# Second layer of a gated cross-attention block: three chunks of low halves in one VectorE instruction, behind the halves of the shift

## The chip, the cores and the metric

The kernel runs on all 8 cores of one Trainium2 chip. Each core is given all the inputs and computes 2 of the 16 batches of the result; the cores don't talk to each other. The metric is the device time in microseconds (us) of the slowest core. PE is TensorE, DVE is VectorE, ACT is ScalarE, POOL is GpSimd and SP is SyncE.

## The reference, cut to what matters

Two layers, each a cross-attention and a feed-forward part with experts, both gated by a tanh. The change touches the cross-attention of the second layer alone: 16 heads of size 8, 56 queries and 1500 keys for each batch.

```python
def _L1_xattn_ref(q, k, v, mask, w_q, w_k, w_v, w_o):
    ...
    scores = jnp.einsum('bhqd,bhkd->bhqk', query, key_) / jnp.sqrt(jnp.asarray(D_K, dtype=query.dtype))
    scores = jnp.where(mask == 0, jnp.asarray(NEG, dtype=scores.dtype), scores)
    attn = jax.nn.softmax(scores, axis=-1)
    out = jnp.einsum('bhqk,bhkd->bhqd', attn, value)
    out = out.transpose(0, 2, 1, 3).reshape(B, -1, H * D_K)
    return out @ w_o.T
...
x = x + jnp.tanh(g_xattn[1]) * _L1_xattn_ref(_layernorm(x, axis=-1), ctx_1024, ctx_1024, mask_1x1xSxS2_ik0, ...)
x = x + jnp.tanh(g_ffn[1]) * _L1_ffn_ref(_layernorm(x, axis=-1), L1_ffn_Wr, L1_ffn_W1, L1_ffn_W2)
```

## The kernel before

The first layer fills some 600 us. It is not touched. The second layer's attention is a loop over `STEPS1` = 16 steps, `tau` = 0 to 15: two batches of 8 pairs of heads. A step's tile has `R1` = 112 rows (a pair of heads by 56 queries), and its 1500 keys lie in 12 chunks of 125 (`KC`, `KP`). Softmax runs as follows.

1. PE computes the scores of tile tau, rows by keys, into three banks of PSUM (`tile_scores`, L907, 3 matmuls of 500 keys).
2. DVE takes the row maxima of them in `maxima`: one reduction over the first two banks (L1574), one over the third (L1577). The second signals `b_m`, which says that the three banks may be written again. It then joins the two into minus the maximum (L1583, one element per row) and splits this number into two bf16 halves, `mh` (L1589 and L1590), which signals `b_h`.
3. PE transposes `mh` (`shift`, L914), and ACT copies it into the row of the queries that shifts the scores (L1213).
4. PE computes the scores a second time, now keys by rows and shifted, in three groups of 4 chunks (L969), and ACT takes the exponential of each group (L1243), which signals `b_E`. The result, `p_f`, is float32 in SBUF.
5. The product with the values uses `p_f` in two bf16 halves. The high half is a view of `p_f`. The low half, `p_l` = `p_f` minus its high half, is computed chunk by chunk: POOL takes chunks 0 to 3, 4 to 7 and 8 in three instructions (L577, signal `b_lo`; 448, 448 and 112 elements for each of 125 partitions), and DVE takes chunks 9 to 11 (`low_part`, L1280, signal `b_lo_d`). Both operands of these subtractions lie in SBUF.
6. PE multiplies (`tile_outputs`, L929): 12 matmuls with the high halves, then 12 with the low halves. Ahead of the low matmul of a chunk it waits for the signal of the instruction that made it.

Each engine runs its own list in order, and the steps overlap by this list. In step tau, PE runs, for tau from 2 to 13: `tile_scores(tau + 2)` once `b_m` says that the maxima of tile tau + 1 are taken; the first 8 matmuls of L969 for tile tau; `shift(tau + 1)`, which waits for `b_h`; the last 4 of L969; and `tile_outputs(tau - 1)`. Steps 14 and 15 have matmuls that merge the outputs of the first batch (`merge_outputs`, L939) and no new scores; step 15 has no shift either. DVE's list has `maxima(tau + 2, tau)` for tau from 0 to 13: the maxima and halves of tile tau + 2 and, between them, the low halves of tile tau. For tau = 14 and 15 only the low halves are left.

In `maxima` as it stands, DVE's order is: reduction L1574, reduction L1577, low halves of chunks 9 and 10 (224 elements), L1583, low halves of chunk 11 (112 elements), L1589, L1590. `vector_lows(tau)` gives the chunks of each instruction and the number of exponentials of the step that must be done ahead of it; `pool_lows(tau)` does so for POOL.

Of the kernel before, what the change touches and what calls it, by code (L numbers as in the profile page):

```python
# [84 lines left out]
STEPS1 = OWN_B * T1  # L85
# [32 lines left out]
def flamingo(nc, x_T, x_rows, ctx_rows, ctx_T, w_fold, small_d, mask_d, earlier_d, W1_d, W2_d, w_l1, V1_d, V2_d, out):  # L118
    stack = ExitStack()
    with stack:  # L120
# [5 lines left out]
        def sem(name):  # L126
            if name not in sems:
                sems[name] = stack.enter_context(nc.semaphore(name))
            return sems[name]
# [125 lines left out]
        def bank(k, n=512, p=P):  # L255
            return ps[0:p, k * 512:k * 512 + n]
# [41 lines left out]
        def high(v):  # L298

            return v.bitcast(BF16).rearrange("p (n two) -> p n two", two=2)[:, :, 1]  # L300
# [47 lines left out]
        def pool_lows(tau):  # L348

            return ((0, 4, 1), (4, 8, 2), (8, 9, 3)) if tau < STEPS1 - 1 else ((0, 4, 1),)  # L350

        def vector_lows(tau):

            return ((9, 11, 3), (11, 12, 3)) if tau < STEPS1 - 1 else ((4, 6, 2), (6, 8, 2), (8, 10, 3), (10, 12, 3))

        def load_cT(issuer, b, k):
            part = slice(LOW_T * k, LOW_T * (k + 1))
# [235 lines left out]
        def _(pe):  # L593
# [322 lines left out]
            def tile_outputs(tau):  # L916
                j, b = tau % T1, tau // T1
                if tau:
                    pe.wait_ge(sem("b_ev"), tau)
                for a in range(2):  # L920
                    if a == 0:
                        pe.wait_ge(sem("b_E"), 3 * tau + 3)
                    for k in range(KC):
                        for ready, before, lows in (("b_lo", 3, pool_lows(tau)), ("b_lo_d", 2, vector_lows(tau))):
                            for i, (first, _, _) in enumerate(lows):
                                if a and k == first:
                                    pe.wait_ge(sem(ready), before * tau + i + 1)
                        part = slice(R1 * k, R1 * (k + 1))
                        last = pe.matmul(bank(6, R1, VW), vals[b][:, k, j, 0:VW],  # L929
                                         p_l[:, tau % 2, part] if a else high(p_f[:, tau % 2, part]),  # L930
                                         start=a + k == 0, stop=a + k == KC)
                last.then_inc(sem("b_O"), 1)
# [22 lines left out]
            for tau in range(STEPS1):  # L955
# [22 lines left out]
                if tau == 0:  # L978
                    pe.wait_ge(sem("v_ones"), OWN_B)
                else:  # L980
                    tile_outputs(tau - 1)
# [8 lines left out]
            for kind in (1, 0):  # L990
                merge_outputs(OWN_B - 1, kind, range(3))
            tile_outputs(STEPS1 - 1)
            for kind in (1, 0):
                merge_outputs(OWN_B - 1, kind, range(3, 4))
# [268 lines left out]
        def _(dve):  # L1263
            chain = [0]

            def link(ins):

                chain[0] += 1
                ins.then_inc(sem("dve_chain"), 1)
                dve.wait_ge(sem("dve_chain"), chain[0])  # L1270

            def mark(ins):

                chain[0] += 1
                ins.then_inc(sem("dve_chain"), 1)
                return chain[0]

            def minus(dst, src, hi, scale=None):
                if scale is None:
                    return dve.tensor_tensor(dst, src, hi, ALU.subtract)  # L1280
                return dve.scalar_tensor_tensor(dst, src, scale, hi, ALU.mult, ALU.subtract)
# [203 lines left out]
            for g in range(1 - LEAD, TILES + 1):  # L1485
                if g >= 1:
                    scale_outputs(g - 1)
                tau = g + LEAD - 2
# [82 lines left out]
            def maxima(tau, low=None):  # L1571

                dve.wait_ge(sem("b_Sq"), 2 * tau + 1)
                dve.tensor_reduce(mx[0:R1, 0:1], ps[0:R1, 0:1024].rearrange("p (j k) -> p j k", k=512)[:, :, 0:BANKK],  # L1574
                                  mybir.AxisListType.XY, ALU.max)
                dve.wait_ge(sem("b_Sq"), 2 * tau + 2)
                dve.reduce_max(mx[0:R1, 1:2], bank(2, BANKK, R1), AX).then_inc(sem("b_m"), 1)  # L1577
                if low == 0:
                    dve.wait_ge(sem("kv_lo"), 12)
                if low is not None:  # L1580
                    low_part(low, vector_lows(low)[0])
                dve.wait_ge(sem("b_m"), tau + 1)
                max_done = mark(dve.tensor_scalar(mx[0:R1, 2:3], mx[0:R1, 0:1], mx[0:R1, 1:2], -1.0, ALU.max, ALU.mult))  # L1583
                if low is not None:
                    low_part(low, vector_lows(low)[1])
                if tau >= 2:
                    dve.wait_ge(sem("b_shT"), tau - 1)
                dve.wait_ge(sem("dve_chain"), max_done)
                link(dve.tensor_copy(mh[:, tau % 2, 0:1], mx[0:R1, 2:3]))  # L1589
                dve.tensor_tensor(mh[:, tau % 2, 1:2], mx[0:R1, 2:3], mh[:, tau % 2, 0:1], ALU.subtract).then_inc(sem("b_h"), 1)  # L1590

            def low_part(tau, chunks):
                first, end, thirds = chunks
                dve.wait_ge(sem("b_E"), 3 * tau + thirds)
                part = slice(R1 * first, R1 * end)
                minus(p_l[:, tau % 2, part], p_f[:, tau % 2, part], high(p_f[:, tau % 2, part])).then_inc(sem("b_lo_d"), 1)
# [6 lines left out]
            for k in range(2):  # L1603
                query_tiles_low(k)
            maxima(0)
            for k in range(2, T1 // 2):
                query_tiles_low(k)
            maxima(1)
            for tau in range(STEPS1):
                j, b = tau % T1, tau // T1  # L1610
                if tau + 2 < STEPS1:
                    maxima(tau + 2, tau)
                else:
                    for chunks in vector_lows(tau):
                        low_part(tau, chunks)
                if j == MERGE[1] + 1 and b:
                    scale_outputs(b - 1)
# [124 lines left out]
```

## Time and profile before

| what | value |
|---|---|
| time, median of 3 runs | 709.11 us (707.43 to 709.17) |
| profiled execution | 708.35 us |
| its span on the slowest core (core 2) | 706.4 us |
| spans of the other cores | 698.2 to 705.0 us |
| busy over the span: PE, DVE, ACT, POOL | 92%, 65%, 68%, 71% |
| the loop of the second layer on core 2, first scores to the last product with the values | 614.0 to 677.7 us |

The time of a run is taken around the program, and the span runs from the first to the last instruction of one core; in the profiled execution the first is 1.95 us longer. Busy shares are averages over stages with different limits, so the stage of the change has to be read by itself. In rows of the timeline, a name such as L1280 is the line of the code, the shape is partitions by elements, and two starts on one engine are at times closer together than the first one's duration, because instructions without a wait between them overlap.

### The profile page before, as it was taken

Reading aid. Unit: us, or ns where it says so; the run is one execution under the profiler, and the core shown is the slowest. Engines: PE = TensorE matmul, PEld = TensorE weight load, DVE = VectorE, ACT = ScalarE, POOL = GpSimd, SP = SyncE. Lnnn points to the kernel's source line nnn. Section 1 sums busy time; section 2 is a strip of 40 time slices with the busy share of each in tenths; the row PEclk is TensorE's granted clock in tenths of the full one; section 3 lists DMA queues with packets and bytes.
Section 4 is the critical chain, followed back from the end, with each engine's and each line's share of the span. In section 5 each row is a group of like instructions: output and inputs, shape, how many; then the busy total and the mean of one; then the engine's idle time right before and its main releaser. Section 6 shows DMA issues by size and latency. Waiting matters only on the chain.

```text
span 706.4 us, 16862 instructions; the slowest of 8 cores (698.2 to 706.4 us)
## 1 busy us (share of the span) xinstructions
PE 647.7 (92%) x6787; PEld 489.2 (69%) x6787; DVE 460.6 (65%) x896; ACT 477.8 (68%) x642; POOL 504.9 (71%) x333
## 2 busy tenths in 40 slices
PE   4898999999999999999998799999999778499977
PEld 4455677777777687777766577777776758367876
DVE  4687566666666656647788366556667667599843
ACT  3697577777777657767867577577768686546541
POOL 6489589889887787996887699699977232258700
PEclk9999899999999999999999999999999899679988
DMA  8579699999999899999999999999998827910000
GB/s 246 170 157 203 144 235 223 258 205 245 217 216 215 203 217 206 250 197 225 208 199 226 219 233 248 193 262 214 225 225 184 185 96 147 199 51 2 2 1 4
DMA packets 370221, 129.96 MB, mean 184 GB/s; under 512 B 353776, under 2 KB 360032, under 8 KB 369760
## 3 DMA queue, kind: packets, MB, share of 16 engines
q1 hardware_dynamic: 358048, 107.12, 79.1%
q10 hardware_dynamic: 12096, 21.77, 10.6%
q8 instruction: 54, 0.88, 0.6%
q14 instruction: 23, 0.19, 0.1%
HBM read 39.12 MB, written 1.65 MB: 58 GB/s over the span
## 4 chain that ended last, share of the span: by engine, by line
PE 44%; issue 20%; POOL 13%; DMA 10%; DVE 7%; ACT 3%; SPq 2%; POOLq 0%; DVEq 0%; ACTq 0%
PE ps L723 14%; PE ps L582 5%; PE ps L584 5%; PE ps L583 5%; POOL W L546 3%; PE ps L929 3%; DMA queries_outputs<-k_rows 3%; POOL work L546 3%; POOL third_probabilities L546 3%; POOL context_rows_low L512 2%; DMA W<-third_probabilities 2%; POOL context_T_low L503 2%; DMA W<-W 2%; PE ps L969 2%; PE ps L907 2%
## 5 line engine op out<-in xcount | busy, mean ns | idle before, releaser
L1416 DVE TENSOR_REDUCE tile_score_maxima<-ps 128x1 f32<-128x1500 f32 x112 | 192.5, 1718 | 145.5 <-PE ps L584 145.5
L723 PE MATMUL ps<-context_rows,W 128*128 128x128 bf16 (+1 forms) x2688 | 255.1, 222 | 7.1 <-DMA W<-third_probabilities 3.6
L723 PEld LDWEIGHTS ps<-context_rows,W 128*128 128x128 bf16 (+1 forms) x2688 | 213.9, 97 | 14.5 <-issue 6.3
L723 PE MATMUL ps<-context_rows_low,W 128*128 128x128 bf16 x1344 | 168.3, 220 | 0.0
L1081 ACT ACTIVATE work<-ps,minus_maxima 128x1500 f32<-128x1500 f32 x75 | 113.3, 1511 | 68.6 <-DVE minus_maxima L1423 68.6
L546 POOL TENSOR_TENSOR work<-work 128x1500 bf16<-128x1500 f32 x38 | 116.1, 3057 | 37.1 <-ACT work L1091 31.5
L546 POOL TENSOR_TENSOR third_probabilities<-third_probabilities 128x1500 bf16<-128x1500 f32 x37 | 112.5, 3042 | 36.6 <-ACT third_probabilities L1091 33.9
L723 PEld LDWEIGHTS ps<-context_rows_low,W 128*128 128x128 bf16 x1344 | 131.7, 98 | 6.3 <-issue 1.6
L582 PE MATMUL ps<-context_T,queries_outputs 128*128 128x500 bf16 x336 | 128.6, 383 | 1.8 <-DVE rcol L1480 1.6
L546 POOL TENSOR_TENSOR W<-work,x_rows 128x1500 bf16<-128x1500 f32 x37 | 112.7, 3047 | 22.0 <-ACT x_rows L1091 19.3
L584 PE MATMUL ps<-context_T,queries_outputs 128*128 128x500 bf16 x336 | 128.5, 382 | 0.0
L583 PE MATMUL ps<-context_T_low,queries_outputs 128*128 128x500 bf16 x336 | 125.0, 372 | 0.0
L1081 ACT ACTIVATE third_probabilities<-ps,minus_maxima 128x1500 f32<-128x1500 f32 x37 | 55.9, 1511 | 33.4 <-DVE minus_maxima L1423 33.4
L584 PEld LDWEIGHTS ps<-context_T,queries_outputs 128*128 128x128 bf16 x336 | 32.3, 96 | 41.9
L577 POOL TENSOR_TENSOR work<-work 125x448 bf16<-125x448 f32 (+1 forms) x46 | 39.0, 872 | 27.5 <-ACT work L1243 27.5
L1091 ACT ACTIVATE third_probabilities<-third_probabilities 128x1500 bf16<-128x1500 f32 x37 | 53.8, 1453 | 5.7 <-DMA W<-third_probabilities 4.6
L1091 ACT ACTIVATE work<-work 128x1500 bf16<-128x1500 f32 x38 | 55.2, 1453 | 3.5 <-DMA W<-work 2.3
L1091 ACT ACTIVATE x_rows<-work 128x1500 bf16<-128x1500 f32 x37 | 53.8, 1454 | 1.8 <-DMA W<-x_rows 0.6
L582 PEld LDWEIGHTS ps<-context_T,queries_outputs 128*128 128x128 bf16 x336 | 32.6, 97 | 28.4 <-DVE queries_outputs L1360 1.9
L1411 DVE TENSOR_SCALAR outputs_scaled<-ps,reciprocal_sums 128x128 f32<-128x128 f32 x112 | 38.0, 340 | 21.8 <-PE ps L723 21.2
L583 PEld LDWEIGHTS ps<-context_T_low,queries_outputs 128*128 128x128 bf16 x336 | 32.5, 97 | 27.9
L512 POOL TENSOR_TENSOR context_rows_low<-context_rows 128x512 bf16<-128x512 f32 x48 | 51.4, 1073 | 0.2 <-POOL stacked_query_weights L527 0.2
(286 smaller groups left out, 966.8 us busy)
## 6 DMA issues: line engine op xcount, KB each, us to landing
context_rows<-in_ctx_rows ACTq DMA_DIRECT2D x42, 256.0 KB, 3.9
context_T<-in_ctx_T ACTq DMA_DIRECT2D x42, 250.0 KB, 4.2
W<-in_W SPq DMA_DIRECT2D x3, 768.0 KB, 5.3
queries_outputs<-k_rows SPq DMA_DIRECT2D x6, 375.0 KB, 13.1
M_N_split<-in_V SPq DMA_DIRECT2D x1, 2048.0 KB, 24.8
context_rows<-in_ctx_rows SPq DMA_DIRECT2D x6, 256.0 KB, 7.6
context_T<-in_ctx_T SPq DMA_DIRECT2D x6, 250.0 KB, 7.0
W<-in_W SPq DMA_DIRECT2D x5, 256.0 KB, 4.4
```

The costliest lines, as they stand in the source:

```text
L512: pool.tensor_tensor(cx_part(b % 2, 1, part), cx_float(b % 2)[:, part], cx_part(b % 2, 0, part), ALU.subtract).then_inc(sem("cx_lo"), 1)
L546: pool.tensor_tensor(lo, prob_f[tau % RING], hi, ALU.subtract).then_inc(sem("p_lo"), 1)
L577: pool.tensor_tensor(p_l[:, tau % 2, part], p_f[:, tau % 2, part], high(p_f[:, tau % 2, part]), ALU.subtract).then_inc(sem("b_lo"), 1)
L582: pe.matmul(dst, w(0), m(0), start=start, stop=False, skip_group_check=True)
L583: pe.matmul(dst, w(0), m(1), start=False, stop=False, skip_group_check=True)
L584: return pe.matmul(dst, w(1), m(0), start=False, stop=stop, skip_group_check=True)
L723: last = pe.matmul(outputs_of(tau), v[0:n, a, c, :], cx_part(b % 2, low, slice(C * c, C * (c + 1)))[0:n], start=a + c + low == 0, stop=a = ...
L929: last = pe.matmul(bank(6, R1, VW), vals[b][:, k, j, 0:VW], p_l[:, tau % 2, part] if a else high(p_f[:, tau % 2, part]), start=a + k == 0, ...
L1081: act.activation(prob_f[tau % RING].rearrange("p (j k) -> p j k", k=BANKK), scores_of(tau), ACT.Exp, bias=m_neg[:, tau % 4:tau % 4 + 1], a ...
L1091: act.activation(prob_rows[tau % RING][0][:, 0:NK], prob_f[tau % RING], ACT.Copy).then_inc(sem("p_hi"), 1)
L1411: dve.tensor_scalar(o_n[:, tau % 4, :], outputs_of(tau), rden[:, tau % 8:tau % 8 + 1], None, ALU.mult).then_inc(sem("pv_out"), 1)
L1416: dve.tensor_reduce(m_raw[:, tau % 4:tau % 4 + 1], scores_of(tau), mybir.AxisListType.XY, ALU.max, negate=True).then_inc(sem("m_raw"), 1)
```

## The change

The low halves of DVE's three chunks become one instruction of 336 elements, for tau from 0 to 14, and in `maxima` this instruction comes last, behind L1589 and L1590. PE counts the signals of DVE's low halves accordingly: one for each of these steps in place of two. For tau = 15, DVE's four instructions stay as they are.

```diff
         def vector_lows(tau):
-            return ((9, 11, 3), (11, 12, 3)) if tau < STEPS1 - 1 else ((4, 6, 2), (6, 8, 2), (8, 10, 3), (10, 12, 3))
+            return ((9, 12, 3),) if tau < STEPS1 - 1 else ((4, 6, 2), (6, 8, 2), (8, 10, 3), (10, 12, 3))
...
-                        for ready, before, lows in (("b_lo", 3, pool_lows(tau)), ("b_lo_d", 2, vector_lows(tau))):
+                        for ready, before, lows in (("b_lo", 3, pool_lows(tau)), ("b_lo_d", 1, vector_lows(tau))):
...
                 dve.reduce_max(mx[0:R1, 1:2], bank(2, BANKK, R1), AX).then_inc(sem("b_m"), 1)
-                if low == 0:
-                    dve.wait_ge(sem("kv_lo"), 12)
-                if low is not None:
-                    low_part(low, vector_lows(low)[0])
                 dve.wait_ge(sem("b_m"), tau + 1)
                 max_done = mark(dve.tensor_scalar(mx[0:R1, 2:3], mx[0:R1, 0:1], mx[0:R1, 1:2], -1.0, ALU.max, ALU.mult))
-                if low is not None:
-                    low_part(low, vector_lows(low)[1])
                 if tau >= 2:
                     dve.wait_ge(sem("b_shT"), tau - 1)
                 dve.wait_ge(sem("dve_chain"), max_done)
                 link(dve.tensor_copy(mh[:, tau % 2, 0:1], mx[0:R1, 2:3]))
                 dve.tensor_tensor(mh[:, tau % 2, 1:2], mx[0:R1, 2:3], mh[:, tau % 2, 0:1], ALU.subtract).then_inc(sem("b_h"), 1)
+                if low == 0:
+                    dve.wait_ge(sem("kv_lo"), 12)
+                if low is not None:
+                    low_part(low, vector_lows(low)[0])
```

## Rows read from the trace of the kernel before

**Rows 1.** The head of the profile's page.

```profile
span 706.4 us, 16862 instructions; the slowest of 8 cores (698.2 to 706.4 us)
```

**Rows 2.** The chain that ended last, steps 2 and 7 (start us, us, what).

```profile
627.66 0.77 PE ps L907 x3
...
628.88 0.14 PE ps L914
...
630.69 0.77 PE ps L907 x3
...
643.26 0.77 PE ps L907 x3
...
644.48 0.08 issue
644.56 0.21 PE ps L914
...
646.43 0.77 PE ps L907 x3
```

**Rows 3.** Timeline, starts of tile scores in step 4 and of step 14's merge.

```profile
633.66 0.84 PE L907 MATMUL ps<-queries_outputs,stacked_queries 107*112 107x500 bf16 x3
...
665.41 1.99 PE L939 MATMUL ps<-sq,pick 128*128 128x56 f32 x16
```

**Rows 4.** Timeline of one step in the steady state (start us, us, engine, line).

```profile
641.74 2.65 POOL L577 TENSOR_TENSOR work<-work 125x448 bf16<-125x448 f32 x3 [0.53 <-ACT work L1243]
...
642.26 0.67 DVE L1577 TENSOR_REDUCE mx<-ps 112x1 f32<-112x500 f32 x1
...
642.85 0.38 DVE L1280 TENSOR_TENSOR work<-work 125x224 bf16<-125x224 f32 x1
643.15 0.20 DVE L1583 TENSOR_SCALAR mx<-mx 112x1 f32<-112x1 f32 x1
...
643.19 0.84 PE L907 MATMUL ps<-queries_outputs,stacked_queries 107*112 107x500 bf16 x3
643.27 0.88 DVE L1280 TENSOR_TENSOR work<-work 125x112 bf16<-125x112 f32 x1
...
644.25 0.16 DVE L1590 TENSOR_TENSOR minus_max_halves<-mx,minus_max_halves 112x1 bf16<-112x1 f32 x1
...
644.33 1.19 DVE L1574 TENSOR_REDUCE mx<-ps 112x1 f32<-112x1000 f32 x1
```

**Rows 5.** Timeline of the same step, POOL's second instruction by itself.

```profile
642.63 1.39 POOL L577 TENSOR_TENSOR work<-work 125x448 bf16<-125x448 f32 x1
```

**Rows 6.** Groups of 633 to 661 us by shape (count, busy us, mean ns).

```profile
L1280 DVE TENSOR_TENSOR work<-work 125x112 bf16<-125x112 f32 x9 | 7.9, 880 | 0.0
```

**Rows 7.** Timeline of steps 0 to 2.

```profile
620.26 0.67 DVE L1577 TENSOR_REDUCE mx<-ps 112x1 f32<-112x500 f32 x1
620.85 2.15 POOL L577 TENSOR_TENSOR work<-work 125x448 bf16<-125x448 f32 x3 [13.88 <-ACT work L1243]
620.97 0.21 DVE L1583 TENSOR_SCALAR mx<-mx 112x1 f32<-112x1 f32 x1
...
621.21 0.16 DVE L1589 CAST minus_max_halves<-mx 112x1 bf16<-112x1 f32 x1
621.40 0.40 DVE L1590 TENSOR_TENSOR minus_max_halves<-mx,minus_max_halves 112x1 bf16<-112x1 f32 x1
...
624.40 2.15 POOL L577 TENSOR_TENSOR work<-work 125x448 bf16<-125x448 f32 x3 [1.40 <-ACT work L1243]
...
624.60 0.75 DVE L1590 TENSOR_TENSOR minus_max_halves<-mx,minus_max_halves 112x1 bf16<-112x1 f32 x1
...
627.59 0.84 PE L907 MATMUL ps<-queries_outputs,stacked_queries 107*112 107x500 bf16 x3
627.59 0.27 DVE L1280 TENSOR_TENSOR work<-work 125x112 bf16<-125x112 f32 x1
...
628.26 1.20 DVE L1574 TENSOR_REDUCE mx<-ps 112x1 f32<-112x1000 f32 x1
```

## The prediction

> **What bounds the kernel now.** I read the page first. Its head gives the span of the profiled execution, 706.4 us [rows 1], and the groups of the page with the most time lie in the first layer, which the change leaves alone. So the question is what one step of the second layer's loop costs, and which engine sets it. The next view was the chain that ended last. Through the whole loop it runs over PE: scores, second scores, shift, product with the values. Step 2 and step 7 of it look alike but for one place [rows 2]. In step 2 the transpose of the shift follows the matmuls ahead of it at once and takes 0.14 us of the chain. In step 7 there are 0.08 us of issue, in which PE waits, and then 0.21 us, the transpose no longer being overlapped with what is ahead of it. Together that is 0.15 us more, and the step's length says the same: 630.69 - 627.66 = 3.03 us against 646.43 - 643.26 = 3.17 us [rows 2].
>
> Then I read the timeline, to see how many steps are long. Step 4 begins at 633.66 and the merge of step 14 at 665.41 [rows 3]. These are ten steps, 4 to 13, of 31.75 / 10 = 3.175 us each. Steps 2 and 3 are of the short kind. The other seven cores show the same two lengths.
>
> Who is late in the long steps? The signal that PE's transpose waits for is that of L1590, and DVE has no gap in such a step: its instructions follow each other from L1577 to the next L1574 [rows 4]. One of them is out of line. The low halves of one chunk, 112 elements, take 0.88 us, while those of two chunks, 224 elements, take 0.38 [rows 4], and the same 112 elements took 0.27 in step 2, when POOL was idle [rows 7]. All nine of the stretch have a mean of 880 ns [rows 6]. So 0.61 us of it is a wait, and POOL's rows show for what. POOL's second instruction begins at 642.63 and takes 1.39 us [rows 5], where its first took 642.63 - 641.74 = 0.89 [rows 4, 5]. DVE's 224 elements came in at 642.85 and went through unhindered, POOL lost 0.50 us, and DVE's next subtraction was in turn let in only at 643.27 + 0.61 = 643.88, shortly before POOL's end at 644.02. The first steps show the same with L1590 itself. It takes 0.16 us otherwise [rows 4], but 0.40 and 0.75 beside POOL [rows 7]. In both cases it got in 0.79 us after POOL's row began (621.64 - 620.85, 625.19 - 624.40). L1583 and L1589, which read one operand, took no longer beside POOL (0.21 and 0.16) [rows 7]. So two subtractions on DVE and POOL, each with two operands in SBUF, exclude each other, and one that comes about 0.2 us after POOL's row starts may still be the first.
>
> The long step is therefore a loop over four engines. PE's second scores release ACT, ACT releases POOL, POOL's second instruction (made longer by DVE's first subtraction) holds DVE's second one, behind it come L1589 and L1590, and PE's transpose waits for L1590.
>
> **The change part by part.** All times here are counted from the start of a PE step.
>
> *Joining the instructions.* From 0.27 us for 112 elements and 0.38 for 224 [rows 4, 7] a further chunk costs 0.11, so 336 elements should take 0.49 us in place of 0.38 + 0.27 = 0.65. Rows begin about 0.08 us before the end of the one ahead where nothing is waited for (L1590 ends at 644.41, L1574 starts at 644.33), so it costs the queue 0.41. No row has 336 elements. As bounds I take 0.38 (no more than 224 elements) and 1.10 (0.49 and the wait of 0.61 which the present instruction shows).
>
> *Moving L1583, L1589 and L1590 ahead of it.* Now they follow the reduction directly and with their own dependences bare: from the end of L1577 to L1583 0.04 us, then 0.24 to L1589 and 0.19 to L1590 [rows 7]. DVE's cycle without any hold-up is then 1.11 (L1574, 1.19 less the overlap) + 0.67 (L1577) + 0.04 + 0.24 + 0.19 + 0.08 + 0.41 = 2.74 us. That is below PE's 3.03, so there are 0.29 us to spare. The overlap that the two subtractions gave to these small dependences is lost. It costs nothing as long as DVE has slack; without that cover it would be about 0.3 us a step.
>
> *The new hold-up.* POOL's first instruction begins 641.74 - (643.19 - 3.175) = 1.73 us into the step, and its second at 2.62. DVE's L1574 can't start before 0.67 (628.26 - 627.59) [rows 7], so L1590 is there at 0.67 + 1.11 + 0.67 + 0.04 + 0.24 + 0.19 = 2.92 at the earliest, 0.30 behind the start of POOL's second row. I take it to be held until 2.62 + 0.79 = 3.41, ending at 3.57. The joined subtraction starts at 3.49, just ahead of POOL's third row (2.62 + 0.89 = 3.51), goes first and ends at 3.98. The next L1574 can start at 3.90, which is 0.87 into the next step. The pattern then repeats: L1590 would be ready at 3.12 and is let in at 3.41 again. DVE is paced by POOL, and POOL by PE.
>
> *Who waits then.* The shift's halves are ready at 3.57, and the transpose comes 628.88 - 627.66 = 1.22 into the next step, at 4.25: with 0.15 us from L1590's end to the transpose (644.56 - 644.41) 0.53 to spare, where they are 0.15 late now. The three banks are free again at 0.87 + 1.78 = 2.65, and PE wants them at 3.03: 0.38 to spare. The low halves of chunks 9 to 11 come later than before, at 3.98, but the product that reads them starts at about 3.03 + 1.7 and needs them in its last three matmuls only. POOL's third instruction, whose chunk is needed just ahead of these, slips by about 0.3 us to some 4.2 and has the same cover. No DMA is issued or moved, and one wait and one signal less per step is inside the terms above.
>
> The Trainium skill (SBUF — State Buffer, section on the two separate sides of SBUF) says that DVE and GpSimd share one pair of ports under an exclusive lock, that a DVE instruction with two SBUF inputs takes part in it against a GpSimd instruction that reads SBUF, and that whichever starts first holds it for the whole instruction. By that rule, if "starts" is the start of the row, POOL's third instruction, which follows its second without a gap, would be ahead of the joined one. The 224 elements that got in 0.22 us after POOL's row began [rows 4, 5] speak for a later taking of the lock. The sum by the rule is the third case below.
>
> **The sum.** Steps 4 to 13 become as long as step 2: 10 x (3.175 - 3.03) = 1.45 us. Steps 2 and 3 have nothing to give. In steps 0, 1, 14 and 15 PE's chain waits for exponentials or runs the merges, and there I count nothing. Against the profiled execution's 708.35 us that is 706.9. Its time lies 0.76 below the median of 709.11, inside the spread of the runs; from the median it is 707.7. That is 0.2% less, and about 0.3% is what a measurement of this kernel can tell from no change.
>
> **The rivals.**
>
> 1. *PE's loop is freed (the forecast).* 707.7 us, chance 0.66. For it: steps 2 and 3, in which L1590 was in time, already ran at 3.03.
>
> 2. *No gain.* Something else takes the wait's place at 3.17, such as PE's own queue of weights, and the step stays. 709.1 us, chance 0.14. Against it: the two kinds of steps differ by nothing but the lateness of L1590.
>
> 3. *Half a gain: POOL's third instruction goes first.* The joined one is held until POOL's third ends, at 3.51 + 0.37 = 3.88 (2.15 - 2 x 0.89 = 0.37 [rows 7]), and L1574 starts at 4.29. The banks are then free at 4.29 + 1.78 + 0.05 = 6.12, and PE wants them at 2 x 3.03 = 6.06. The step gets 3.06 to 3.09, since it is shared over two steps or falls on one: gain 0.9 to 1.2 us, 708.1, chance 0.13.
>
> 4. *Slower: DVE becomes the bound, held twice a step at independent moments.* Its cycle of 2.74 passes today's 3.175 once it is held for more than 0.44 us a step. Held by a whole POOL instruction at L1590 (0.75 - 0.16 = 0.59, as at 624.60 [rows 7]) and again by a third one (0.37), it is 3.70, and twelve steps cost 12 x 0.52 = 6 us: 715. Against it: POOL's work starts at a fixed place of PE's step, so a late DVE meets an idle POOL and no second hold. If the joined one alone is held for 0.61 (my upper bound) and L1590 is free, the cycle is 3.35 and the loss 2 us: 711. Chance of both 0.07.
>
> **How the numbers follow.** The first three cases lie within 1.5 us of each other, and a median of few runs moves by about 1 us by itself, as the three runs shown do. The range of 8 in 10 is 705.9 to 710.2: case 1 with its scatter below, cases 2 and 3 and part of 4 above. By the bound of 0.3% (2.1 us), case 1 ends within it unless scatter adds 0.7 us, which I give a quarter; 0.2 for faster in all. Case 4 and scatter on case 2 give 0.08 for slower, and 0.72 remains for the same.
>
> **What the profile of the changed kernel would show.** Starts of L907 3.03 us apart in steps 2 to 13 (right), or 3.17 (rival 2) or more (rival 4). No issue time ahead of the transpose in the chain. L1280 with 336 elements at 0.49 us once a step (longer by 0.3 or so in rival 3). L1590 at 0.4 to 0.6 us in place of 0.16, and then harmless. POOL's 448 elements at 0.89 us both times, its 112 elements longer. DVE with a gap ahead of L1574 in no step, since it is POOL's release that paces it. The prediction is wrong if L1590's hold goes past the transpose, if the joined instruction is much dearer than 0.49, or if the slowest core's end moves by something outside the loop.

## The result and the profile after

| kernel | median of 22 runs | lowest |
|---|---|---|
| before | 709.25 us | 705.99 us |
| changed | 706.81 us | 703.20 us |

The ratio of the changed kernel to the one before is 0.9962, with a 95% interval from 0.9946 to 0.9978. That is 2.7 us, from 1.6 to 3.8. The ratio leaves out the executions in which the cores of one die ran slower at a lower granted clock, while the medians are of all 22, so these lie only 2.4 us apart. The forecast of 707.7 us (0.9980) had the direction and, as the rows below show, the mechanism of the loop, and it lies just outside the interval on the small side. In the profiled execution the changed kernel took 708.59 us. Its slowest core is core 5 with a span of 706.8 us; in the kernel before it was core 2 with 706.4. The slowest core of one execution is that whose first layer happened to end late, so the stretch of the change has to be compared by itself.

The chain that ended last, step 6 on core 5 (start us, us, what), to set beside [rows 2]:

```profile
641.37 0.77 PE ps L907 x3
...
642.60 0.14 PE ps L914
...
644.41 0.77 PE ps L907 x3
```

The issue time ahead of the transpose is gone, the transpose takes 0.14 us of the chain again, and the step is 644.41 - 641.37 = 3.04 us, where it was 3.17. Steps 4 to 13 on the timeline, beside [rows 3]:

```profile
635.24 0.84 PE L907 MATMUL ps<-queries_outputs,stacked_queries 107*112 107x500 bf16 x3
...
665.56 1.99 PE L939 MATMUL ps<-sq,pick 128*128 128x56 f32 x16
```

Ten steps take 30.32 us in place of 31.75, which is 1.43 us less. All eight cores have the same 3.03 a step. The busy times of 33 us of the loop (the stretch 632 to 665, core 5 after and core 2 before) say which engine is the bound now:

```profile
632.00:665.00 33.00, 33.00 (x437) 27.36 (x435) 31.13 (x66) 20.87 (x54) 27.03 (x33) 1.00 0.01 2
```

The columns are the length, the busy time of PE, of PE's weight loads, of DVE, ACT and POOL with their counts, the granted clock of PE, the DMA share and GB/s. PE has no gap; in the kernel before, the same stretch had PE busy for 32.24 and DVE for 32.66. One step of the timeline after, beside [rows 4, 5] (L1579, L1583 and L1584 are the former L1583, L1589 and L1590; its PE step begins at 638.27):

```profile
639.14 1.19 DVE L1574 TENSOR_REDUCE mx<-ps 112x1 f32<-112x1000 f32 x1
640.25 0.66 DVE L1577 TENSOR_REDUCE mx<-ps 112x1 f32<-112x500 f32 x1
640.95 0.21 DVE L1579 TENSOR_SCALAR mx<-mx 112x1 f32<-112x1 f32 x1
641.27 0.16 DVE L1583 CAST minus_max_halves<-mx 112x1 bf16<-112x1 f32 x1
641.46 0.38 DVE L1584 TENSOR_TENSOR minus_max_halves<-mx,minus_max_halves 112x1 bf16<-112x1 f32 x1
641.75 0.50 DVE L1280 TENSOR_TENSOR work<-work 125x336 bf16<-125x336 f32 x1
642.17 1.19 DVE L1574 TENSOR_REDUCE mx<-ps 112x1 f32<-112x1000 f32 x1
```

```profile
639.99 2.49 POOL L577 TENSOR_TENSOR work<-work 125x448 bf16<-125x448 f32 x3 [0.54 <-ACT work L1243]
...
640.88 0.93 POOL L577 TENSOR_TENSOR work<-work 125x448 bf16<-125x448 f32 x1
```

L1584 takes 0.38 us where it took 0.16, so it is held until 641.46 + 0.22 = 641.68. That is 0.80 us after POOL's second row began (640.88), and 3.41 into the PE step. The joined subtraction follows at 641.75, unhindered, and the next L1574 starts at 642.17. That is 0.87 into the next PE step (641.30). These places are 3.41, 3.48, 3.90 and 0.87 us; the forecast had 3.41, 3.49, 3.90 and 0.87. The hold-up that cost time ahead of the shift's halves still costs DVE 0.22 us a step, but the halves are ready 0.5 us before PE wants them. What POOL lost moved to its third instruction. By shape, 633 to 661 us, beside [rows 6]:

```profile
L577 POOL TENSOR_TENSOR work<-work 125x112 bf16<-125x112 f32 x10 | 7.1, 707 | 0.0
...
L1280 DVE TENSOR_TENSOR work<-work 125x336 bf16<-125x336 f32 x10 | 5.0, 496 | 0.0
L1584 DVE TENSOR_TENSOR minus_max_halves<-mx,minus_max_halves 112x1 bf16<-112x1 f32 x9 | 3.4, 379 | 0.3
```

### The profile page after: what moved, and what is told of

Its sections match the earlier page's. It is cut to its first block, busy times and chain, and to the rows that moved or that the text cites. A ratio compares the mean times of both kernels' runs of the same rounds, so it can differ in the third digit from the quotient of the medians.

```text
span 706.8 us, 16847 instructions; the slowest of 8 cores (695.5 to 706.8 us)
## 1 busy us (share of the span) xinstructions
PE 647.7 (92%) x6787; PEld 487.9 (69%) x6787; DVE 455.3 (64%) x881; ACT 478.0 (68%) x642; POOL 504.3 (71%) x333
## 4 chain that ended last, share of the span: by engine, by line
PE 67%; DMA 8%; DVE 7%; issue 6%; POOL 5%; SPq 4%; ACT 3%; DVEq 0%; POOLq 0%; ACTq 0%
PE ps L723 24%; PE ps L582 9%; PE ps L584 9%; PE ps L583 9%; DMA queries_outputs<-k_rows 3%; PE ps L929 3%; PE ps L969 2%; SPq L400 2%; PE ps L907 2%; DVE tile_score_maxima L1416 2%; POOL work L546 2%; DMA W<-third_probabilities 1%; PE ps L1009 1%; PE ps L606 1%; PE ps L733 1%
## 5 line engine op out<-in xcount | busy, mean ns | idle before, releaser
L723 PE MATMUL ps<-context_rows,W 128*128 128x128 bf16 (+1 forms) x2688 | 252.4, 221 | 9.1 <-DMA W<-work 4.0
```

The lines of the kernel that those rows point to most:

```text
L723: last = pe.matmul(outputs_of(tau), v[0:n, a, c, :], cx_part(b % 2, low, slice(C * c, C * (c + 1)))[0:n], start=a + c + low == 0, stop=a = ...
```

## The experiments

Each kernel was timed in five rounds against the kernel before on the same chip. The ratios have intervals of about 0.0028 to either side, so the verdict of most rests on the length of the steps. From step 6 on this is the same on all eight cores of a profile to 0.02 us, in every run.

**Only the move.** The two subtractions stay two, and both come last.

```diff
-            return ((9, 12, 3),) if tau < STEPS1 - 1 else ...
+            return ((9, 11, 3), (11, 12, 3)) if tau < STEPS1 - 1 else ...
...
                 if low is not None:
                     low_part(low, vector_lows(low)[0])
+                    low_part(low, vector_lows(low)[1])
```

> The low halves stay two instructions (224 and 112 elements) but both come behind the halves of the shift. Theory A (the step was long because the 112-element subtraction was held by POOL's second instruction ahead of the shift's halves): moving alone is enough, steps 2 to 13 are 3.03 us apart, DVE's cycle without hold-up is 2.74 + 0.08 = 2.82 us, the halves of the shift get in 0.79 us after POOL's second row begins; ratio as the whole change's, 0.998 by the trace (1.45 us). Theory B (the joining brings the gain, by DVE's shorter queue): steps stay at 3.17, ratio 1.000.

Ratio 0.9991 (0.9964 to 1.0019). The steps are 3.03 us at first and from step 6 on 3.09 or 3.10 in turn with 3.03. Moving alone gives about 10 x 0.145 - 4 x 0.06 = 1.2 us. Theory B fails, since most of the gain comes without the joining, but theory A had no steps of 3.09. The timeline of core 6 shows their beginning:

```profile
637.63 0.66 DVE L1577 TENSOR_REDUCE mx<-ps 112x1 f32<-112x500 f32 x1
638.33 0.21 DVE L1579 TENSOR_SCALAR mx<-mx 112x1 f32<-112x1 f32 x1
639.00 0.16 DVE L1583 CAST minus_max_halves<-mx 112x1 bf16<-112x1 f32 x1 [0.46 <-DVE mx L1579]
639.19 0.28 DVE L1584 TENSOR_TENSOR minus_max_halves<-mx,minus_max_halves 112x1 bf16<-112x1 f32 x1
...
641.70 0.39 PEld L907 LDWEIGHTS ps<-queries_outputs,stacked_queries 107*112 107x112 bf16 x3 [0.16 <-DVE mx L1577]
...
642.20 0.31 DVE L1584 TENSOR_TENSOR minus_max_halves<-mx,minus_max_halves 112x1 bf16<-112x1 f32 x1
```

Once in the loop, between L1579 and L1583, DVE stands for 0.36 us longer than in the other steps (0.67 from start to start in place of 0.31). After this it is so late that L1584 arrives past the second of POOL's instructions and is held by the third. It then frees the three banks 0.06 us late in every second step. DVE did not catch up again before the loop's end.

**Only the joining.** One subtraction of 336 elements, in the place of the former first.

```diff
-            return ((9, 11, 3), (11, 12, 3)) if tau < STEPS1 - 1 else ...
+            return ((9, 12, 3),) if tau < STEPS1 - 1 else ...
...
                 max_done = mark(dve.tensor_scalar(...))
-                if low is not None:
-                    low_part(low, vector_lows(low)[1])
```

> The low halves are one instruction of 336 elements, in the place of the former first, ahead of the join of the maxima. Theory A, worked through with the hold of 0.79 us after POOL's row begins: the joined instruction runs ahead of POOL's second one, L1590 is held by that until about 3.7 us into the step and ends at 3.87, still ahead of the transpose at 4.25; steps of 3.03 us here too, ratio 0.998. Rival (only the place matters, since something with two operands stands ahead of the shift's halves in either case): steps of 3.1 to 3.2 us, ratio 0.9995 to 1.000.

Ratio 0.9963 (0.9937 to 0.9990), and in a second timing 0.9960 (0.9934 to 0.9986). Steps of 3.03 us, all of them. Core 7:

```profile
642.77 0.51 DVE L1280 TENSOR_TENSOR work<-work 125x336 bf16<-125x336 f32 x1
643.20 0.21 DVE L1583 TENSOR_SCALAR mx<-mx 112x1 f32<-112x1 f32 x1
...
643.70 0.39 DVE L1588 TENSOR_TENSOR minus_max_halves<-mx,minus_max_halves 112x1 bf16<-112x1 f32 x1
644.01 1.19 DVE L1574 TENSOR_REDUCE mx<-ps 112x1 f32<-112x1000 f32 x1
```

The joined instruction goes through unhindered and only L1588 (the former L1590) is held, by 0.23. The halves are ready at 644.09, which is 3.86 us into the PE step where 3.87 was expected, and the transpose comes at 644.48. So the joining frees PE's loop by itself, and the move does until DVE's one delay. What had to go was a long subtraction that stands ahead of the shift's halves and asks for entry behind POOL's second.

**DVE's low halves from one operand.** The kernel before, in its order:

```diff
-                minus(p_l[...], p_f[...], high(p_f[...])).then_inc(sem("b_lo_d"), 1)
+                dve.tensor_scalar(p_l[...], p_f[...], 2.0 ** -9, None, ALU.mult).then_inc(sem("b_lo_d"), 1)
```

> The order and the two instructions of the kernel before, but DVE's low halves of its chunks are computed as the float32 value times a constant, an instruction with one operand in SBUF; so these low halves are only of the size of the true ones, not their values. Theory A (two-operand subtractions on DVE and POOL exclude each other): the 112 elements take under 0.3 us in place of 0.88, POOL's second instruction 0.89 in place of 1.39, steps of 3.03 us without any change of order, ratio 0.998. Rival (DVE's order and its dependences make it late, whatever POOL does): 3.17 stays, ratio 1.000. Third: a one-operand instruction takes part in the exclusion too; then the rows stay at 0.88 and 1.39.

Ratio 0.9985 (0.9957 to 1.0013). Steps of 3.03 us, but not by theory A's way. Means by shape, 633 to 650 us:

```profile
L1596 DVE TENSOR_SCALAR work<-work 125x112 bf16<-125x112 f32 x6 | 4.9, 824 | 0.0
...
L1596 DVE TENSOR_SCALAR work<-work 125x224 bf16<-125x224 f32 x5 | 1.4, 276 | 0.0
```

The 112 elements are still held: 0.82 us, more than the 0.28 of twice as many. The third case of the expectation held for DVE. An instruction with one operand takes part in the exclusion too; it only is faster (0.28 for 224 elements, where the subtraction takes 0.38), and with DVE that much earlier, POOL's 448 elements lose little (mean 967 ns). The shift's halves are then ready at 642.85, and the transpose comes at 643.15. As a proof that it is POOL which holds DVE, this run doesn't serve.

**POOL reads nothing.** The kernel before again, but POOL fills its chunks with zeros:

```diff
-                    pool.tensor_tensor(p_l[...], p_f[...], high(p_f[...]), ALU.subtract
-                                       ).then_inc(sem("b_lo"), 1)
+                    pool.memset(p_l[:, tau % 2, part], 0.0).then_inc(sem("b_lo"), 1)
```

> The kernel before in DVE's order and instructions, but POOL writes zeros into its chunks of the low halves in place of subtracting, so that POOL reads nothing; the low halves of chunks 0 to 8 are left out of the product. Theory A (POOL's reading instruction is what holds DVE's): the 112 elements take 0.27 us in place of 0.88, DVE's cycle is 2.6 us, steps of 3.03, ratio 0.998. Rival (the 0.88 is DVE's own, from a dependence or from having two operands): 0.88 and steps of 3.17 stay. Third (POOL's writes hold DVE's as well): something between, by the length of the zero fills.

Ratio 0.9992 (0.9965 to 1.0020), and in a second timing 0.9982 (0.9954 to 1.0009). Steps of 3.03 us. Core 1 (lines are one lower):

```profile
642.40 1.06 POOL L577 MEMSET work<- 125x448 bf16 x3 [1.97 <-ACT work L1242]
642.49 0.67 DVE L1576 TENSOR_REDUCE mx<-ps 112x1 f32<-112x500 f32 x1
643.25 0.39 DVE L1279 TENSOR_TENSOR work<-work 125x224 bf16<-125x224 f32 x1
643.56 0.21 DVE L1582 TENSOR_SCALAR mx<-mx 112x1 f32<-112x1 f32 x1
643.68 0.27 DVE L1279 TENSOR_TENSOR work<-work 125x112 bf16<-125x112 f32 x1
...
644.06 0.16 DVE L1589 TENSOR_TENSOR minus_max_halves<-mx,minus_max_halves 112x1 bf16<-112x1 f32 x1
644.40 1.20 DVE L1573 TENSOR_REDUCE mx<-ps 112x1 f32<-112x1000 f32 x1 [0.18 <-PE ps L906]
```

Same DVE list, and the 112 elements take 0.27. DVE now waits for PE ahead of its first reduction. So the 0.61 us came from POOL. But POOL's three fills are short and end at 643.46, before these 112 elements start at 643.68. So the run shows that the wait goes when POOL isn't at work; whether a fill of the same length would have held DVE, it doesn't show.

**How much slack DVE has.** The changed kernel with a row maximum over 224 or 600 elements behind the joined subtraction, whose result nobody reads:

```diff
                     low_part(low, vector_lows(low)[0])
+                    dve.reduce_max(mx[0:R1, 3:4], mask_rows[0:R1, 0:224], AX)
```

> The changed kernel with one more DVE instruction behind the joined subtraction in each of the 14 calls of the maxima: a row maximum over 224 elements whose result nobody reads, about 0.38 us (1.04 ns per element and 0.15, from 1000 elements in 1.19 and 500 in 0.67), 0.30 in the queue. Theory A: DVE's cycle without hold-up grows from 2.74 to 3.04 us, which uses up the 0.29 to spare; steps of 3.03 to 3.15 us, where the three banks come free just when PE wants them; ratio 0.998 to 1.000. Rival (DVE has no slack, or more than the 0.29): steps of 3.3 us, or 3.03 without exception.

Ratio 1.0000 (0.9978 to 1.0021). Steps of 3.11 and 3.24 us in turn, one of 3.46. The gain is used up, and by more than expected.

> As the run before, with a row maximum over 600 elements, about 0.77 us, 0.69 in the queue. Theory A: DVE becomes the bound, with a cycle of at least 3.43 us and at most 0.2 us of hold-up on top; steps 2 to 13 of 3.43 to 3.6 us, so 0.26 to 0.43 above the 3.17 of the kernel before: 3 to 5 us slower than that, ratio 1.004 to 1.008. Rival (PE's loop hides it): under 3.3 us.

Ratio 1.0050 (1.0022 to 1.0078). Steps of 3.50 us, one of 3.85. DVE is the bound here and nothing holds it, so its own cycle can be read. Core 4:

```profile
643.00 1.19 DVE L1574 TENSOR_REDUCE mx<-ps 112x1 f32<-112x1000 f32 x1
644.11 0.67 DVE L1577 TENSOR_REDUCE mx<-ps 112x1 f32<-112x500 f32 x1
644.81 0.21 DVE L1579 TENSOR_SCALAR mx<-mx 112x1 f32<-112x1 f32 x1
644.83 0.39 PEld L907 LDWEIGHTS ps<-queries_outputs,stacked_queries 107*112 107x112 bf16 x3 [0.91 <-DVE mx L1577]
...
645.13 0.16 DVE L1583 CAST minus_max_halves<-mx 112x1 bf16<-112x1 f32 x1
645.32 0.16 DVE L1584 TENSOR_TENSOR minus_max_halves<-mx,minus_max_halves 112x1 bf16<-112x1 f32 x1
645.40 0.50 DVE L1280 TENSOR_TENSOR work<-work 125x336 bf16<-125x336 f32 x1
645.82 0.77 DVE L1589 TENSOR_REDUCE mx<-acked_mask_bias_and_ones 112x1 f32<-112x600 bf16 x1
...
646.50 1.19 DVE L1574 TENSOR_REDUCE mx<-ps 112x1 f32<-112x1000 f32 x1
```

The cycle is 646.50 - 643.00 = 3.50, of which the filler is 0.68 (645.82 to 646.50). Without it 2.82 us remain, not 2.74. The 0.08 lie between L1579 and L1583: 0.32 in place of the 0.24 of [rows 7]. In the steady steps L1583 has a second wait, for the transpose of two tiles before, which the first tiles don't have. The changed kernel agrees: on its slowest core the first two tiles, which lack the wait, have 0.25 from L1579 to L1583, and all later ones 0.31 or 0.32. That the wait is what costs 0.08 is still my reading, as no run took it away. DVE's slack against PE's 3.03 is then 0.21 us, and adding 0.30 overshoots by 0.09, to 3.12 without any hold. That is the short one of the two lengths with the small filler.

**The rest of the 2.7 us.** The ten steps give 1.43 us, the runs 2.7. To see whether the joined instruction has a second effect, or whether it is scatter, the changed kernel was timed twice more, and the kernel before twice against itself.

> The changed kernel as it is, once more. The traces put its gain at 1.45 us on every core (ratio 0.9980), the 22 runs at 2.7 us (0.9962, from 0.9946 to 0.9978). If the difference is scatter of the first layer, this ratio lies nearer to 0.998, and those of the two runs above with 3.03 us steps scatter around the same value; if the change has a second gain outside the loop, all three lie at 0.996.

> The changed kernel once more. So far the three timings of kernels with the joined instruction lie at 0.9962 to 0.9968, those of kernels with the same 3.03 us steps but two instructions at 0.9985 to 0.9992. If fewer DVE instructions bring something outside the loop (theory C), this one and the next lie near 0.9965 again, and the two after them 0.002 higher; if it is scatter (theory A alone), all three of the 3.03 us kernels scatter around 0.998 without that order.

> The joined instruction in its former place once more (steps of 3.03 us). Theory C: 0.9965. Theory A: 0.998, with a scatter of 0.0014.

> POOL fills zeros in place of the low halves of chunks 0 to 8, two DVE instructions, once more (steps of 3.03 us). Theory C: 0.999. Theory A: 0.998, with a scatter of 0.0014.

> The kernel before, unchanged, timed as if it were a change. Steps 4 to 13 of 3.17 us on all cores. Its ratio shows what scatter alone makes of five rounds: 1.000 expected; a distance of 0.001 to 0.002 from it would mean that the distances of the other ratios from 0.998 are scatter.

> The kernel before, timed as if it were a change, once more: 1.000 in either theory, and its distance from that is scatter.

| kernel | ratios |
|---|---|
| changed | 0.9962 (22 runs), 0.9968 (0.9939 to 0.9997), 0.9976 (0.9950 to 1.0002) |
| only the joining | 0.9963, 0.9960 |
| POOL's zero fill, two instructions | 0.9992, 0.9982 |
| only the move; one operand | 0.9991; 0.9985 |
| before against itself | 1.0012 (0.9984 to 1.0039), 0.9971 (0.9942 to 0.9999) |

The kernel before against itself came out at 0.9971 once, with an interval that leaves out 1. So five rounds can be off by 0.003, which is 2 us and more than the 1.43 of the steps. All kernels with 3.03 us steps have the same loop in their profiles. The five ratios with a joined instruction, though, all lie below the four without.

The profiles show more than the ten steps. From the merge of step 14 (L939) to the end of a core's span, the 24 cores of the three profiles of the kernel before take 41.20 us on average, and those of the changed kernel 40.68. The 0.52 us between them come after the first 14 us, in the feed-forward part, and go with TensorE's granted clock there. The stretch from 26 to 37 us behind the merge, core 2 before and core 1 after, has PE's clock third from the end:

```profile
691.41:702.41 11.00, 10.15 (x71) 9.58 (x70) 3.15 (x9) 2.68 (x7) 0.00 (x0) 0.84 0.01 1
```

```profile
688.24:699.24 11.00, 9.15 (x77) 8.58 (x75) 4.12 (x10) 2.76 (x7) 0.00 (x0) 1.00 0.01 1
```

Within it, on core 2 before, the clock falls from its upper level (1.00, 2.4 GHz) to its lower one (0.50, 1.2 GHz), although PE had no gap ahead of the fall:

```profile
691.41:694.41 3.00, 3.00 (x27) 2.89 (x26) 0.78 (x2) 1.17 (x3) 0.00 (x0) 1.00 0.02 5
695.11:697.90 2.79, 2.79 (x15) 2.79 (x14) 0.39 (x1) 0.79 (x2) 0.00 (x0) 0.50 0.00 0
```

The same 8 matmuls take 1.92 us there, and 1.06 on core 1 of the changed kernel:

```profile
695.11 1.92 PE L1009 MATMUL ps<-xn,M_N_split 128*128 128x112 f32 x8
```

```profile
692.51 1.06 PE L1009 MATMUL ps<-xn,M_N_split 128*128 128x112 f32 x8
```

This second fall (0.84 over the stretch) stands on all 24 cores of the kernel before and on 4 of the 24 of the changed one; the other 20 have 1.00. On 12 of these 20 the clock is in turn lower in the stretch from 15 to 26 us behind the merge, 0.53 or 0.54 in place of 0.69, which takes part of the gain back. The lengths follow this: the cores with 0.69 and then 1.00 take 40.0 to 40.3 us from the merge to the end, those with 0.53 or 0.54 and then 1.00 take 40.6 to 41.0, and those with 0.69 and then 0.84 take 41.2 to 41.4, where the kernel before has 41.0 to 41.4. The slowest core of the first profile, core 5, is one of the 4. The second fall's absence goes with the shorter steps and not with the joining: the zero fill (twice) and the one operand have it on 4 of 24 cores too, while the changed kernel with the small filler, whose steps are as long as before, has it on 7 of 8. Why it stays away is not shown.

From the first scores to the end of the span, then, the average core has 93.29 us before and 91.32 after: 1.97 us less, of which 1.43 in steps 4 to 13 and 0.52 behind them. That lies inside the interval of 1.6 to 3.8. The kernels with two instructions and 3.03 us steps throughout (zero fill twice, one operand) have 91.07, no more than the changed kernel. So in the profiles the joining has no effect of its own behind the first scores, and the first layer is not touched by any of these edits. That leaves scatter of the whole program for the order of the ratios; it is the likeliest reading and not shown by itself.

## Why the prediction was right, and where it was off

*The bound.* It held, though the early steps were read too evenly: on core 4 of the kernel before step 2 took 3.46 us, and only steps 3 to 13 are alike on all eight cores. The long step was a loop PE, ACT, POOL, DVE, PE. Freeing it in three different ways (join, another DVE instruction, another POOL instruction) gave steps of 3.03 us throughout, and a fourth, the move, gave them until DVE's one delay and then 3.09 or 3.10 in turn with 3.03.

*The joined instruction* was put at 0.49 us and measured 0.496.

*The new hold-up* was put at a release 3.41 us into the step and measured there. The next reduction was put at 0.87 and measured at 0.87. The Trainium skill (SBUF — State Buffer, section on the two separate sides of SBUF) says whichever of the two engines starts first holds the shared pair of ports for the whole instruction. In the changed kernel the joined instruction had its row start at 641.75, and POOL's third followed at about 641.77 (640.88 + 0.89) and took 0.71 in place of 0.37, so here the trace agrees. It does not agree to the row's end or by the row's start: L1584 was let in at 641.68, 0.13 us before the row of POOL's second ended (640.88 + 0.93 = 641.81), and in the kernel before DVE's 224 elements got in 0.22 us after the start of a row of POOL [rows 4, 5]. Rival 3, POOL's third instruction going ahead of the joined one, didn't occur. In the kernel with the move alone POOL's third did go first from the delay on, ahead of L1584.

*The dependences laid bare* were mis-sized: the step from the join of the maxima to the first half was priced at 0.24 us from the first tiles, which lack a wait that the steady steps have, and it is 0.32. DVE's slack is 0.21 and not 0.29 us. It did no harm, because POOL's release paced DVE anyway.

*Who excludes whom* was read too narrowly. I took it that two operands in SBUF were needed, since L1583 and L1589 with one operand of one element went through beside POOL. The one-operand instruction over 112 elements was held all the same. And "about 0.2 us after POOL's row starts may still be the first" is no rule. In the kernel with the move alone L1584 started 0.09 us after POOL's third row (642.20 against 641.22 + 0.89 = 642.11) and was held. In the kernel before, DVE's 224 elements got in 0.22 after a row's start. The latter waited for nothing and may have asked for entry while L1577 was still running, which POOL's delay of 0.50 fits. L1584 can't ask before L1583 is done. That is argued, not tested.

*The sum* was 1.45 us a core for steps 4 to 13, and the profiles show 1.43. What it left out is the part behind the loop, where it counted nothing: there the average core gained 0.52 us more, because TensorE's clock mostly no longer fell a second time in the feed-forward part (0.84 over that stretch on 24 of 24 cores before, on 4 of 24 after). The prediction had named an end of the slowest core that moves by something outside the loop as a sign of being wrong. On the average core a quarter of the 1.97 us behind the first scores is of this kind. The measured 2.7 us are 0.7 more than these 1.97. The interval allows for that, and no profile shows a cause. The scatter that I allowed for, about 1 us for a median, was too small: the two timings of the kernel before against itself differ by 0.0041, which is 3 us.

## What to carry to other kernels

When one instruction on DVE shows two lengths for the same shape, subtract them and look at what POOL has at that time. Put the instructions that read SBUF at length where their hold-up has slack, behind the value that another engine waits for, and have as few of them as possible. An engine whose own cycle is close to the bound's can keep a single delay for the rest of a short loop, as in the kernel with the move alone, so slack counts as much as busy time. Where a change is worth 0.2%, the length of a step in the trace settles what the loop gained, and the time of the whole program does not. But compare the stretches behind the loop too, with their granted clock and over all cores of several profiles: the slowest core of the first profile alone would have hidden the 0.52 us.

## What the runs showed of the hardware that I had not expected

- An instruction with one operand in SBUF, float32 in and bf16 out, ran at 0.28 us for 224 elements where a subtraction of two operands took 0.38, and it was held beside POOL's subtraction as the latter is (0.82 us for 112 elements). The Trainium skill (SBUF — State Buffer, section on who interferes with whom) says that copies and tensor_scalar on DVE can enter modes that use the shared ports as well, when their operands meet certain conditions. The 0.82 us of this instruction agree; L1583 and L1589, with one element per row, were not held (0.21 and 0.16 us beside POOL [rows 7]).
- In three of the kernels (the move alone and both fillers) DVE stood once in the loop for 0.35 or 0.36 us more between L1579 and L1583, at the same iteration in each and and on all eight cores (with the larger filler that step took 3.85 in place of 3.50 on each). In the changed kernel no such gap is to be seen, and its DVE list is 14 or 15 instructions shorter. The length of the list alone isn't it either: the kernels with the two subtractions in their old place have a list as long as that of the move alone, and no such gap. It isn't the wait for the transpose, which had long been done. What it is stays open.
- In the feed-forward part of the second layer TensorE's granted clock fell from 1.00 to 0.50 while PE was busy without a gap, on all 24 cores in three profiles of the kernel before. With a loop 1.43 us shorter ahead of it, it did so on 4 of 24.
